# Attention with a routing step beside it: which engine does the small work, and at which pair of a tile

### What does this kernel compute?

```python
# x: (4, 128, 56, 56); 8 heads of 16; queries 3136 an image, keys 784 an image
q = ln_c(x) @ Wq                                   # k, v from a strided 2x2 convolution of ln_c(x)
attn = softmax(q @ k.T * scale + bias)             # bias = pos_emb[REL...], (3136, 784)
x = x + (attn @ v) @ proj_w + proj_b
t = tokens(x)                                      # 12544 tokens of 128
# feed-forward with 8 experts on ln_t(t): 2 of 8 by softmax(ln_t(t) @ Wr + br), ties to the lower index
xn = layernorm(ln_t(t))                            # two normalisations, one after the other
y_e = gelu(xn_e @ W1[e] + b1[e]) @ W2[e] + b2[e]
out = t + sum over the two experts of weight * y_e
```

### What was edited?

The bias of four pairs a tile instead of five is added on PE, at pairs 4, 11, 18 and 25. On DVE the reciprocal moves from pair 8 to 15 and the residual add (behind the projection) from 5 to 9; on PE the projection moves from step 1 to 3 of a tile's 14. From DVE to POOL go the scaling of the logits, the row scale and shift, and the search of the places (products and a tree of additions in place of DVE's sums), from ACT to POOL the normalisation of the rows (8 operations for every two tiles). POOL does them ahead of its `scale` and `scatter_rows`. DVE's choice of the experts and ACT's and DVE's token work move by one to two pairs. Everything that is computed stays.

```diff
@@ -178,7 +178,7 @@
         bias_r = sb(parts, "bias_r", [KC, BROWS, FEAT], F32R)
         bias_l = sb(parts, "bias_l", [KC, BROWS, FEAT], F32R)
         SLOTS, PSLOTS = 3, 3
-        PE_PAIRS = (3, 9, 14, 19, 25)
+        PE_PAIRS = (4, 11, 18, 25)
         LAG = 2
         mid = ExitStack()
         kst = [sb(mid, f"kst{s}", [128, HPT, NK], F32R) for s in range(2)]
@@ -204,8 +204,8 @@
         rw = sb(route, "rw", [TT, V, SUB, TOPK, ROW], F32)
         stats = sb(route, "stats", [TT, VS, 6], F32)
         mv = sb(route, "mv", [TT, VS, 2], F32)
-        small = sb(route, "small", [TT, 14, VS], F32)
-        lg = sb(route, "lg", [TT, 9, VS, E], F32)
+        small = sb(route, "small", [TT, 15, VS], F32)
+        lg = sb(route, "lg", [TT, 11, VS, E], F32)
         oh_b = sb(route, "oh_b", [TT, VS, E], BF16)
         idx = sb(route, "idx", [TT, VS, TOPK], I32)
         ge = sb(route, "ge", [1, E, NBLK], F32)
@@ -264,6 +264,7 @@
 
         f_in, w_src_in, w_split, w_out = sem("f_in"), sem("w_src_in"), sem("w_split"), sem("w_out")
         sum_in, r_done, r_out, bc_in = sem("sum_in"), sem("r_done"), sem("r_out"), sem("bc_in")
+        lgb_done, route_step = sem("lgb_done"), sem("route_step")
         xr_in = [sem(f"xr_in{u}") for u in range(V)]
         x2_out = [sem(f"x2_out{u}") for u in range(V)]
         on_done, proj_done, x2_done, tr_done = sem("on_done"), sem("proj_done"), sem("x2_done"), sem("tr_done")
@@ -658,12 +659,64 @@
                 for g in range(NG):
                     nc.gpsimd.tensor_tensor(ob[:, m % V, g], ob[:, m % V, g], bc[:, g], ALU.mult).then_inc(on_done, 1)
 
+            def wide(a):
+                return a.unsqueeze(2).broadcast_to([TT, VS, E])
+
+            def per_expert(a):
+                return a.unsqueeze(1).broadcast_to([TT, VS, E])
+
+            (R1, V2, R2, R12, SHIFT_T, M1, M2, GAP_T, TMP, TMP2, VR) = (small[:, c] for c in (1, 2, 4, 5, 6, 7, 8, 9, 11, 12, 14))
+            RAW, LG, LGB, EQ, CAND, OH1, OH2, POS = (lg[:, c] for c in (0, 1, 2, 9, 10, 5, 7, 8))
+            st = Steps(pool, route_step)
+
+            def scale_logits(i):
+
+                pool.wait_ge(rt_done, i + 1)
+                pool.wait_ge(lg_done, i + 1)
+                st.did(nc.gpsimd.tensor_tensor(LG, RAW, wide(R1), ALU.mult))
+                st.did(nc.gpsimd.tensor_tensor(VR, mv[:, :, 1], R1, ALU.mult))
+                st.wait()
+                nc.gpsimd.tensor_tensor(LGB, LG, per_expert(br_sb[:]), ALU.add).then_inc(lgb_done, 1)
+                nc.gpsimd.tensor_tensor(V2, VR, R1, ALU.mult).then_inc(v2_done, 1)
+                pool.wait_ge(rt2_done, i + 1)
+                st.did(nc.gpsimd.tensor_tensor(R12, R1, R2, ALU.mult))
+                st.wait()
+                st.did(nc.gpsimd.tensor_tensor(VR, mv[:, :, 0], R12, ALU.mult))
+                st.wait()
+                st.did(nc.gpsimd.tensor_scalar(SHIFT_T, VR, -1.0, None, ALU.mult))
+                st.wait()
+                need(pool, row_out, 16 * TOPK * VS * i)
+                for u in range(V):
+                    for a in range(SUB):
+                        c = u * SUB + a
+                        nc.gpsimd.tensor_scalar(rw[:, u, a, :, 0:C], xt2[:, u, a].unsqueeze(1).broadcast_to([TT, TOPK, C]),
+                                                R12[:, c:c + 1], SHIFT_T[:, c:c + 1], ALU.mult, ALU.add).then_inc(row_done, 1)
+
+            def find_rows(i):
+
+                pool.wait_ge(pos_read, i + 1)
+                pool.wait_ge(oh_done, i + 1)
+                st.did(nc.gpsimd.tensor_tensor(EQ, OH1, POS, ALU.mult))
+                st.did(nc.gpsimd.tensor_tensor(CAND, OH2, POS, ALU.mult))
+                st.wait()
+                for of in (EQ, CAND):
+                    st.did(nc.gpsimd.tensor_tensor(of[:, :, 0:4], of[:, :, 0:4], of[:, :, 4:8], ALU.add))
+                st.wait()
+                for of in (EQ, CAND):
+                    st.did(nc.gpsimd.tensor_tensor(of[:, :, 0:2], of[:, :, 0:2], of[:, :, 2:4], ALU.add))
+                st.wait()
+                need(pool, row_out, 16 * TOPK * VS * i)
+                for of in (EQ, CAND):
+                    st.did(nc.gpsimd.tensor_tensor(of[:, :, 0:1], of[:, :, 0:1], of[:, :, 1:2], ALU.add))
+                st.wait()
+                for k, of in enumerate((EQ, CAND)):
+                    nc.gpsimd.tensor_copy(idx[:, :, k:k + 1], of[:, :, 0:1]).then_inc(idx_done, 1)
+
             def scatter_rows(i):
-                need(pool, row_out, 16 * TOPK * VS * i)
                 for u in range(V):
                     nc.gpsimd.tensor_copy(rw[:, u, :, :, C:ROW].bitcast(I32),
                                           pair_no[:, (V * i + u) * SUB:(V * i + u + 1) * SUB, :].unsqueeze(3)).then_inc(pid_done, 1)
-                pool.wait_ge(idx_done, i + 1)
+                pool.wait_ge(idx_done, TOPK * (i + 1))
                 pool.wait_ge(row_done, VS * (i + 1))
                 pool.wait_ge(pid_done, V * (i + 1))
                 for u in range(V):
@@ -674,6 +727,9 @@
                                 rw[:, u, a, k, :], None).then_inc(row_out, 16)
 
             for n in range(NT + 3):
+                if routed(n) is not None:
+                    scale_logits(routed(n))
+                    find_rows(routed(n))
                 if 1 <= n <= NT:
                     scale(n - 1)
                 if routed(n) is not None:
@@ -780,27 +836,20 @@
                 need(act, row_done, VS * (m // V))
                 nc.scalar.activation(xt2[:, m % V].rearrange("p a c -> p (a c)"), ps[0:TT, 5, 0:SUB * C], ACT.Copy).then_inc(copied, 1)
 
-            def normalise(i, u, a):
-
-                need(act, row_out, 16 * TOPK * VS * i)
-                c = u * SUB + a
-                nc.scalar.activation(rw[:, u, a, :, 0:C], xt2[:, u, a].unsqueeze(1).broadcast_to([TT, TOPK, C]), ACT.Identity,
-                                     bias=small[:, 6, c:c + 1], scale=small[:, 5, c:c + 1]).then_inc(row_done, 1)
-
             def beside(n, p):
 
                 if p == 2 and 1 <= n <= NT:
                     take_o(n - 1, 1)
                 if p == 15 and n < NT:
                     take_o(n, 0)
-                if p == 20 and 2 <= n < NT + 2:
+                if p == 22 and 2 <= n < NT + 2:
                     copy_tokens(n - 2)
                 if n % 2 == 1 and n >= 3:
                     i = (n - 3) // 2
-                    if p == 25:
+                    if p == 26:
                         act.wait_ge(mv_done, 2 * i + 2)
                         nc.scalar.activation(small[:, 0], mv[:, :, 1], ACT.Ln, bias=eps_k[0:TT]).then_inc(lnt_done, 1)
-                    if p == 26:
+                    if p == 27:
                         act.wait_ge(lnt_done, i + 1)
                         nc.scalar.activation(small[:, 1], small[:, 0], ACT.Exp, scale=-0.5).then_inc(rt_done, 1)
                 i = routed(n)
@@ -811,10 +860,6 @@
                     if p == 5:
                         act.wait_ge(ln2_done, i + 1)
                         nc.scalar.activation(small[:, 4], small[:, 3], ACT.Exp, scale=-0.5).then_inc(rt2_done, 1)
-                    if p == 9:
-                        act.wait_ge(scale_done, i + 1)
-                    if 9 <= p < 9 + VS:
-                        normalise(i, (p - 9) // SUB, (p - 9) % SUB)
                     if p == 17:
                         act.wait_ge(gap_done, i + 1)
                         nc.scalar.activation(small[:, 10], small[:, 9], ACT.Exp).then_inc(ratio_done, 1)
@@ -1035,77 +1080,54 @@
             def beside(n, p):
 
                 m = n - 1
-                if p == 8 and 0 <= m < NT:
+                if p == 15 and 0 <= m < NT:
                     dve.wait_ge(sum_in, 16 * NG * GRP * (m + 1))
                     nc.vector.reciprocal(sums[:, m % V], sums[:, m % V]).then_inc(r_done, 1)
                 m = n - 2
                 if 0 <= m < NT:
                     u = m % V
-                    if p == 5:
+                    if p == 9:
                         dve.wait_ge(proj_done, m + 1)
                         dve.wait_ge(xr_in[u], 16 * (m // V + 1))
                         need(dve, x2_out[u], 16 * (m // V))
                         nc.vector.scalar_tensor_tensor(x2[:, u], ps[:, 5, 0:QT], vecs[:, 3:4], xr[:, u], ALU.add, ALU.add).then_inc(x2_done, 1)
-                    if p == 22:
+                    if p == 24:
                         dve.wait_ge(copied, m + 1)
                         for a in range(SUB):
                             mm = nc.vector.bn_stats(stats[:, u * SUB + a], xt2[:, u, a])
                         step(mm)
-                    if p == 24:
+                    if p == 25:
                         steps.wait()
                         for a in range(SUB):
                             mm = nc.vector.bn_aggr(mv[:, u * SUB + a], stats[:, u * SUB + a])
                         mm.then_inc(mv_done, 1)
                 if n % 2 == 1 and n >= 3:
                     i = (n - 3) // 2
-                    if p == 26:
```

(46 more changed lines are left out.)

### Where does the old version spend its time?

The page is one execution under the profiler, slowest core; times in us unless marked ns, Lnnn a source line. Parts: engine busy times, 40 slices in busy tenths (PEclk is TensorE's granted clock), DMA queues, the critical chain, the costliest instruction groups (busy, mean ns, idle before and its releaser), DMA issues.

```text
span 1860.4 us, 29978 instructions
## 1 busy us (share of the span) xinstructions
PE 1490.1 (80%) x8804; PEld 829.5 (45%) x8804; DVE 1243.1 (67%) x2072; ACT 1182.4 (64%) x1744; POOL 611.3 (33%) x607
## 2 busy tenths in 40 slices
PE   4678508998998999987899988989518999999823
PEld 2346303333333333332333333333218999999712
DVE  1343427777776667875777777777536888888667
ACT  2343407877777767875778778878517888878600
POOL 3222120003041230421304123133163777777700
PEclk8797858998898878997889899989858999999955
DMA  9654373122224221234212132131166666666499
GB/s 221 223 202 170 126 117 64 46 57 57 50 58 92 65 56 46 63 68 87 57 46 62 43 70 66 44 75 41 37 168 179 187 190 194 185 182 193 131 273 284
DMA packets 156731, 212.78 MB, mean 114 GB/s; under 512 B 39552, under 2 KB 132192, under 8 KB 156480
## 3 DMA queue, kind: packets, MB, share of 16 engines
q1 hardware_dynamic: 133904, 166.23, 34.2%
q0 software_dynamic: 14656, 32.39, 6.1%
q10 hardware_dynamic: 8064, 12.85, 2.1%
HBM read 139.41 MB, written 73.28 MB: 114 GB/s over the span
## 4 chain that ended last, share of the span: by engine, by line
PE 44%; issue 18%; DVE 11%; DMA 9%; ACT 7%; SPq 5%; POOL 5%; POOLq 0%; DVEq 0%; ACTq 0%
PE ps L1339 10%; DVE sbias L1005 8%; PE ps L1423 8%; PE ps L1433 8%; PE ps L1322 7%; ACT prob L775 5%; SPq L480 4%; PE ps L1327 3%; DMA yt<-y_dram 3%; PE ps L1328 2%; DMA sums<-ob 2%; PE ps L1350 2%; POOL rows L672 2%; PE ps L1412 1%; DMA strip<-pos_of 1%
## 5 line engine op out<-in xcount | busy, mean ns | idle before, releaser
L1005 DVE TENSOR_TENSOR sbias<-ps,bias 112x896 f32<-112x896 f32 x644 | 680.4, 1083 | 263.3 <-PE ps L1322 223.2
L775 ACT ACTIVATE prob<-sbias 112x896 f32<-112x896 f32 x644 | 602.3, 947 | 273.8 <-DVE sbias L1005 206.3
L1322 PE MATMUL ps<-qst,kst 49*112 49x448 f32 x1568 | 312.3, 452 | 140.4 <-DVE sbias L1005 81.7
L1339 PE MATMUL ps<-prob,vst 112*32 112x448 f32 x3136 | 420.7, 612 | 2.4 <-ACT prob L775 1.5
L1322 PEld LDWEIGHTS ps<-qst,kst 49*112 49x112 f32 x1568 | 129.1, 184 | 465.6 <-issue 216.9
L659 POOL TENSOR_TENSOR ob<-ob,bc 128x448 f32<-128x448 f32 x56 | 63.1, 1149 | 752.8 <-DMA bc<-r_dram 752.8
L686 POOL DMA_INDIRECT y_dram<-yv,xb x219 | 270.2, 1234 | 107.9 <-issue 75.4
L672 POOL DMA_INDIRECT rows<-rw,idx x224 | 209.7, 936 | 114.9 <-issue 67.0
L1423 PE MATMUL ps<-x_r,w1c 128*128 128x384 f32 x584 | 168.5, 349 | 0.9 <-DMA w1c<-w_dram 0.9
L1433 PE MATMUL ps<-h_r,w2c 128*128 128x384 f32 x584 | 167.4, 347 | 0.5 <-ACT yc L855 0.5
L1183 DVE TENSOR_TENSOR h_l<-hs,h_r 128x768 fp32r<-128x768 f32 x146 | 140.3, 961 | 15.2
(11 more groups left out here) (187 smaller groups left out, 1635.2 us busy)
## 6 DMA issues: line engine op xcount, KB each, us to landing
w1c<-w_dram SPq DMA_DIRECT2D x73, 512.0 KB
qst<-q_parts SPq DMA_DIRECT2D x168, 112.0 KB
xb<-rows SPq DMA_DIRECT2D x73, 193.5 KB, 2.7
q_parts<-qp SPq DMA_DIRECT2D x56, 224.0 KB, 2.0
bc<-r_dram SPq DMA_DIRECT2D x56, 224.0 KB
yt<-y_dram SPq DMA_DIRECT2D x28, 448.0 KB, 8.1
xt<-in_x ACTq DMA_DIRECT2D x28, 224.0 KB, 3.8
xr<-in_x SPq DMA_DIRECT2D x28, 224.0 KB, 3.4
```

Source lines behind the costliest of these rows:

```text
L775: nc.scalar.activation(prob[:, q % PSLOTS, 2 * hp:2 * hp + 2, :], src, ACT.Exp).then_inc(exp_done, 1)
L1005: nc.vector.tensor_tensor(sbias[:, slot], ps[0:KC, BANKS[slot]:BANKS[slot] + 2, 0:QT], bias_rows(qt, r).unsqueeze(1).broadcast_to([KC, 2, ...
L1322: mm = nc.tensor.matmul(ps[0:KC, BANKS[slot] + e, 0:QT], kst[b % 2][rows_e, pair, r * KC:(r + 1) * KC], qst[rows_e, n % 2, pair, :], start ...
L1339: mm = nc.tensor.matmul(ps[j * VW:(j + 1) * VW, 4, 0:QT], vst[b % 2][:, r, GRP * g + j, :], prob[:, q % PSLOTS, j, :], start=(r == 0), sto ...
```

### What were the times without the change?

| | before |
|---|---|
| median of the runs | 1869.6 us |
| the profiled execution, its time / span | 1862.18 us / 1860.4 us |
| mean granted TensorE clock | 0.859 |
| busy of the span: PE / DVE / ACT / POOL | 80% / 67% / 64% / 33% |

### What was expected?

PE's work was taken as the nearest bound, a stall of DVE as the next. Gains and losses of 28 + 15 + 25 + 5 - 10 - 5 = 58 us gave 1812 us, range 1780 to 1848 us.

### What happened to the run time?

The edit saved 4.2% of the run time.

| | before | after |
|---|---|---|
| median of the runs | 1868.0 us (4 runs) | 1805.6 us (4 runs, 1780.2 to 1810.4) |
| ratio | | 0.9583, 95% interval 0.9451 to 0.9715 |
| profiled execution, its time / span | 1862.2 / 1860.4 us | 1807.6 / 1805.8 us |
| attention, first to last bias addition on DVE | 276.8 to 1322.9: 1046.1 us | 272.8 to 1262.3: 989.5 us |
| behind it, to the first expert matmul | 79.4 us | 83.4 us |

The account below looks back on a forecast made before the run.

Parts of the forecast that it names:

- ACT's relief: Attention: ACT loses 4.7 us in every two tiles; with DVE's small operations, off the nearest bound, worth perhaps 5 us.
- 15 us of steadier clock: Attention, PE: without the stalls for the sums, a steadier PE should win back perhaps 15 us more.
- the forecast's first term: Attention, DVE: the reciprocal at pair 8 waits 34.4 us for the sums' DMA; seven pairs later saves 25 to 30 us.
- Four pairs instead of five on PE: Attention, PE: one pair fewer saves 49 us in all; half taken, 25 us, as DVE gets a further add.
- DVE's small work on POOL: Attention, DVE: some 3 us of small operations in two tiles, about its additional add's cost; shares the perhaps 5 us.
- 10 us in the drain: Behind the last tile: POOL's in-order queue must put scaling, normalisation and search between two scatters, a loss of 10 us.
- 5 us for small operations of DVE held up by POOL: DVE: small SBUF operations may be held up by POOL, as 576 ns beside 214 ns suggests; a loss of 5 us.

### Why was the prediction right, and which terms were not?

The forecast was 1812 us and 58 us of gain, measured were 1805.6 us and 62 us (78 us by the ratio). The time and the direction were right; the terms of the sum weren't, and their errors cancelled.

One table serves all that follows. It splits the attention of each kept trace by PE: busy, standing still, and the time at half clock (the granted clock has two levels, 1.2 and 2.4 GHz). The last column is the granted clock of the whole program, averaged over repeated runs. A single trace isn't the mean: that of the kernel before has 0.859 where its 25 later runs have 0.850, so I estimate that in a typical run of it some 30 us more are at half clock and PE works some 15 us longer than its row says.

| kernel | attention, us | PE busy | PE still | at half clock | mean clock of the runs |
|---|---|---|---|---|---|
| before | 1046.1 | 939.0 | 107.1 | 235 | 0.850 (25 runs) |
| before, three places moved | 1076.9 | 990.2 | 86.7 | 369 | 0.829 (10) |
| before, four bias pairs | 1086.0 | 974.4 | 111.6 | 348 | 0.834 (4) |
| before, both of these | 1039.8 | 942.8 | 97.0 | 289 | 0.842 (10) |
| after, normalisations back on ACT | 1040.5 | 944.2 | 96.3 | 299 | 0.839 (4) |
| after | 989.5 | 918.7 | 70.8 | 236 | 0.858 (4) |
| after, five bias pairs | 1006.3 | 926.4 | 79.9 | 225 | 0.855 (4) |
| after, reciprocal back at pair 8 | 1064.9 | 976.2 | 88.7 | 373 | 0.819 (10) |

**The main cause of the gain, and the term that was mis-sized.** The forecast gave ACT's relief, 8 operations of 589 ns for every two tiles, "perhaps 5 us", because ACT, 76% busy, seemed off the nearest bound. The first, fourth, fifth and sixth rows of the table lead from the kernel before to the kernel after in steps. Places and pairs took 6 us off the attention, logits, shift and search on POOL nothing, and the normalisations, moved from ACT to POOL as the last step, 51 of the 57 us: PE stands still for 25 us less and is busy for 25 us less with the same matmuls, because 236 instead of 299 us are at half clock. In device time that one piece given back to ACT costs 54 us (1859.8 us). At full clock a tile with routing takes 36.45 us with the normalisations on ACT and 33.94 us without. The eight operations stand behind eight pairs in a row, and in that stretch ACT was 95% busy (11.45 of 12.00 us). The mean over the attention hid it. Why the share at half clock fell with them wasn't tried apart. Nor does this piece carry the gain without the others: with the reciprocal at its old place the kernel with all of POOL's work took 1888.5 us.

**The reciprocal behind pair 15 instead of 8**, forecast as 28 us of waiting removed and 15 us of steadier clock. The wait for the sums did go (36.4 us in 22 places before, 0.8 us in one after). Put back alone, it cost 83 us, with only 27.3 us of waiting: twice what was forecast, 18 us of it in PE's holes and 58 us in work at half clock. Yet moved alone, together with the projection and the residual add that follow it, the kernel before became slower, 1882.3 us. PE then stood still for 20 us less, which is the forecast's first term in part, but worked 369 instead of 235 us at half clock, which cost 51 us. A clock gain of 15 us isn't there in the two traces, before and after, 235 and 236 us at half clock. The repeated runs, 0.850 against 0.858, would allow one, but the kernel after has only four of them, from 0.852 to 0.870. Whether this term exists stays open.

**Four pairs instead of five on PE**, forecast as 25 us, half of PE's saved 49 us. Five pairs put back cost 24 us, so the size was right, but not the 49 us. These add up the durations of four matmuls that overlap in PE. In the kernel before, at full clock:

```profile
754.65 0.46 PE L1327 MATMUL ps<-bias_r,ident_r 112*112 112x448 f32 x1
754.95 0.36 PE L1328 MATMUL ps<-bias_l,ident_r 112*112 112x448 f32 x1
755.15 0.37 PE L1327 MATMUL ps<-bias_r,ident_r 112*112 112x448 f32 x1
755.36 0.36 PE L1328 MATMUL ps<-bias_l,ident_r 112*112 112x448 f32 x1
755.64 0.58 PE L1339 MATMUL ps<-prob,vst 112*32 112x448 f32 x4
```

From the first of them to the next work it is 0.99 us; at half clock the same distance is 1.76 us in this trace. At the mean clock that makes some 30 us over 28 tiles, an estimate, and not 49. The forecast halved its term for DVE's sake, and that this made up for it is luck. And four pairs alone made the kernel before slower, 1894.4 us: pair 4's bias matmuls then follow the projection at once, ACT waits 40.7 us for them, and 348 us are at half clock. So the size holds only with the projection at its later step. Places and pairs together, without POOL, gave 1856.7 us.

**DVE's small work on POOL** was booked together with ACT's relief. With logits, shift and search on POOL but the rows on ACT the kernel took 1859.8 us, against 1856.7 us with all of it on DVE and ACT: no gain in the time, though a tile with routing became 0.8 us shorter at full clock (37.24 to 36.45 us).

**Against it** the forecast had 10 us in the drain and 5 us for small operations of DVE held up by POOL. The drain grew by 4.0 us (79.4 to 83.4 us). POOL had room there, since before it had waited 27.3 us for the spread sums, now 7.4 us. The hold-up exists but is small, and it changed places: the product that took 557 ns before, while its twin took 214 ns, takes 215 ns once the reciprocal is late and POOL's scaling of the outputs no longer falls beside it. The first row is the kernel before, the second the one with places and pairs only:

```profile
L1098 DVE TENSOR_TENSOR lg<-lg 112x64 f32<-112x64 f32 x11 | 6.1, 557 | 0.0
```

```profile
L1098 DVE TENSOR_TENSOR lg<-lg 112x64 f32<-112x64 f32 x11 | 2.4, 215 | 0.0
```

In the kernel after, an equality of 112x64 elements takes 295 ns instead of 215 ns while POOL works. The Trainium skill, in "GPSIMD Engine Reference", section "8. Key points", says that POOL and VectorE share SBUF interfaces and contend when VectorE reads two inputs from SBUF. These rows agree: the product has two inputs in SBUF. The bias additions, which read one input from PSUM, took 1083 ns before and 1082 ns after.

**What stays open.** The pieces don't add up: put back one at a time they cost 83, 54 and 24 us (from the ratios 98, 56 and 30 us), 161 us for a gain of 62 (184 for 78). For the reciprocal most of it (58 of 75 us of attention), for the normalisations half (25 of 51) is PE's work at half clock. In the traces most falls of the clock stand behind short holes of PE. In the kernel after, 2 us at a time (stretch and its length; busy us and count of PE, PEld, DVE, ACT and POOL; granted clock, DMA share, GB/s):

```profile
505.00:507.00 2.00, 1.68 (x16) 0.43 (x12) 1.97 (x10) 1.72 (x3) 1.09 (x1) 1.00 0.09 19
507.00:509.00 2.00, 0.78 (x8) 0.34 (x9) 1.07 (x2) 1.85 (x2) 1.42 (x4) 0.89 0.82 166
509.00:511.00 2.00, 2.00 (x11) 0.55 (x12) 1.84 (x2) 0.24 (x2) 1.45 (x2) 0.50 1.09 170
```

PE had stood still 1.54 us for DVE, behind the statistics of the tokens, and the clock halved; it came back some 14 us later. After that PE is busy in full and everybody waits for it. In this kernel 17 of the 19 falls stand at that one place of a tile, 8 to 10 us behind the turning of the tokens. The transfers that fill the DMA engines in these rows (0.82 and 1.09) aren't needed for it, since in the kernel before the clock also fell with almost none:

```profile
499.30:501.30 2.00, 1.53 (x10) 0.94 (x14) 2.00 (x5) 1.37 (x2) 0.00 (x0) 1.00 0.03 6
501.30:503.30 2.00, 2.00 (x12) 0.46 (x6) 1.50 (x6) 1.82 (x3) 0.00 (x0) 0.50 0.31 116
```

The Trainium skill, "TensorE: Matmul & The Clock Gate", section "A second HAM failure mode: psum-queue depth-cycling", tells of another kernel in which small idles between groups of matmuls let the clock swing between half and full. The trace agrees. But holes of the same kind also passed without a fall, and which of them bring the clock down in each kernel wasn't isolated; nor was a kernel tried with that hole at the end of a tile filled.

### What carries over to other kernels?

A stretch is bound by the engine that is full in that stretch: look at a window of ten microseconds around a burst of side work, not at the busy share of the whole loop. Side operations behind consecutive pairs of a ring with three slots cost time even on an engine that is idle a quarter of the time: here 4.7 us of them made a tile 2.5 us longer at full clock. Durations of matmuls that overlap don't add up: take the distance of their starts. Where PE's clock moves with its holes, pieces of a change are not additive: price each by putting it back into the finished kernel, look at the time at half clock beside the time standing still, and move the work that fills a hole together with the work that would open it.

### What was unexpected of the hardware?

With 27.3 us of DVE waiting for sums came 83 us of time, with the clock of the attention at 0.83 instead of 0.88. With the reciprocal, the residual add and the projection moved alone, PE stood still for 20 us less and the kernel was still slower. A hole of 1.5 us on PE was followed by some 14 us at half clock. On POOL the scale and shift of 112x256 elements took 561 ns, as fast as the 589 ns on ACT:

```profile
L692 POOL TENSOR_SCALAR rw<-xt,small 112x256 f32<-112x256 f32 x96 | 52.1, 561 | 1.2
```
